# A decoder kernel's first part: the next batch's q, k, v products inside the tail of the attention heads, the residual chain ahead of the rotary work, and five instead of two heads of maxima beside the output products

**Profiler page.** The page is one execution under the profiler, slowest core; times in us unless marked ns, Lnnn a source line. Parts: engine busy times, 40 slices in busy tenths (PEclk is TensorE's granted clock), DMA queues, the critical chain, the costliest instruction groups (busy, mean ns, idle before and its releaser), DMA issues.

```text
span 1542.4 us, 33307 instructions
## 1 busy us (share of the span) xinstructions
PE 1324.1 (86%) x9722; PEld 886.4 (57%) x9723; DVE 1020.8 (66%) x2770; ACT 676.6 (44%) x1310; POOL 652.1 (42%) x1117
## 2 busy tenths in 40 slices
PE   3779888888798887987878799886999999999993
PEld 2336345354363453634535476554888888888883
DVE  7877788779777887788764564433555655555562
ACT  4454654545536536455362565653322323232230
POOL 5251441523515315235051237774355555454551
PEclk9799898998998989989999899998999999999997
DMA  3000302103003021030030435553232322323234
GB/s 133 15 1 14 111 0 69 55 0 123 1 14 110 0 85 38 0 123 0 25 140 14 168 135 131 158 125 124 35 48 48 47 45 48 44 48 48 48 46 124
DMA packets 60621, 97.99 MB, mean 64 GB/s; under 512 B 7583, under 2 KB 51053, under 8 KB 58045
## 3 DMA queue, kind: packets, MB, share of 16 engines
q1 hardware_dynamic: 43533, 76.80, 15.6%
q0 software_dynamic: 17024, 20.53, 8.6%
HBM read 70.11 MB, written 31.60 MB: 66 GB/s over the span
## 4 chain that ended last, share of the span: by engine, by line
PE 46%; issue 21%; DVE 14%; POOL 9%; DMA 4%; ACT 3%; DVEq 1%; POOLq 0%; ACTq 0%; SPq 0%
PE ps L1720 14%; PE ps L1706 13%; PE ps L1453 4%; POOL slot_dram L1303 4%; DMA work_region<-in_wu 3%; PE ps L1419 3%; DVE ps L619 3%; POOL rstd L1214 2%; PE ps L1390 2%; DVE work_region L619 2%; PE ps L1441 2%; PE ps L1639 2%; POOL weights_region L1310 2%; PE ps L1624 1%; PE ps L1694 1%
## 5 line engine op out<-in xcount | busy, mean ns | idle before, releaser
L1196 ACT ACTIVATE work_region<-ps,bup 128x256 f32<-128x256 f32 x312 | 131.0, 471 | 319.8 <-PE ps L1706 316.5
L619 DVE CUSTOM_DVE_ANT_0 ps<-ps,work_region 128x512 f32<-128x512 f32 (+3 forms) x512 | 233.7, 525 | 10.7 <-PE ps L1419 10.6
L1250 POOL TENSOR_SCALAR_AFFINE_SELECT weights_region<-weights_region 128x128 f32<-128x128 f32 x512 | 137.9, 296 | 208.9 <-ACT weights_region L1058 208.5
L1720 PE MATMUL ps<-weights_region,work_region 128*128 x1872 | 218.8, 273 | 5.2 <-issue 1.0
L1706 PE MATMUL ps<-work_region,weights_region 128*128 128x256 f16 x1872 | 212.7, 274 | 1.1 <-DVE work_region L962 1.1
L1058 ACT ACTIVATE weights_region<-ps 128x512 f32<-128x512 f32 (+1 forms) x256 | 166.9, 698 | 88.9 <-PE ps L1441 85.0
L1720 PEld LDWEIGHTS ps<-weights_region,work_region 128*128 128x128 f16 x1872 | 176.8, 98 | 38.3 <-issue 17.1
L1706 PEld LDWEIGHTS ps<-work_region,weights_region 128*128 x1872 | 184.1, 98 | 23.5 <-issue 1.4
L1214 POOL TENSOR_TENSOR rstd<-mv,minus_half 128x1 f32<-128x1 f32 x96 | 61.4, 642 | 266.7 <-DVE mv L513 266.7
L1349 POOL DMA_INDIRECT res_dram<-work_region,g_dest x78 | 134.3, 1722 | 80.1 <-DVE work_region L984 62.2
L1419 PE MATMUL ps<-weights_region 128*128 128x512 f16 (+3 forms) x512 | 135.4, 353 | 31.0 <-DVE work_region L619 29.0
(11 more groups left out here) (150 smaller groups left out, 2071.3 us busy)
## 6 DMA issues: line engine op xcount, KB each, us to landing
work_region<-in_x SPq DMA_DIRECT2D x16, 512.0 KB, 5.6
weights_region<-in_ctx SPq DMA_DIRECT2D x8, 1024.0 KB, 5.6
weights_region<-in_ctxT SPq DMA_DIRECT2D x8, 1024.0 KB, 7.7
work_region<-in_wu SPq DMA_DIRECT2D x8, 1024.0 KB, 7.2
work_region<-in_wd SPq DMA_DIRECT2D x8, 1024.0 KB, 8.9
x_dram<-work_region SPq DMA_DIRECT2D x8, 512.0 KB, 3.0
xh_dram<-work_region SPq DMA_DIRECT2D x8, 512.0 KB, 2.9
xt_dram<-work_region SPq DMA_DIRECT2D x8, 512.0 KB, 3.9
```

What stands on the lines that cost most here:

```text
L619: ins = nc.vector.tensor_tensor_reduce(ps[:, 3 + r, c:c + w], ps[:, 3 + r, c:c + w], mask[:, T - w:T], 1.0, -BIG, ALU.add, ALU.max, mx[:, ...
L1196: nc.scalar.activation(m_gelu[:, q % 2, f % 2, :], ps[:, q, (f % 2) * MB:(f % 2 + 1) * MB], ACT.Gelu, bias=bup[:, bass.ds(e, 1), f:f + 1]. ...
L1250: ins = nc.gpsimd.affine_select(out=v, in_=v, compare_op=ALU.is_ge, fill=0.0, base=0, pattern=[[1, P]], channel_multiplier=-1)
L1720: ins = nc.tensor.matmul(ps[:, 4 + u, i * C:(i + 1) * C], a[:, f, i * P:(i + 1) * P], weights[:, 1, w, bass.ds(e, 1), f * C:(f + 1) * C].r ...
```

**Old kernel.**

| what | before |
|---|---|
| time, median of 3 runs | 1543.36 us (1536.65 to 1546.04) |
| profiled execution, time | 1544.13 us |
| profiled execution, span | 1542.4 us |
| granted TensorE clock, mean | 0.941 |
| TensorE matmul busy | 1324.1 us, 86% |
| VectorE busy | 1020.8 us, 66% |
| ScalarE busy | 676.6 us, 44% |
| GpSimd busy | 652.1 us, 42% |

**Computes.**

```python
def _layernorm(x, eps=1e-05):
    m = jnp.mean(x, axis=-1, keepdims=True); v = jnp.var(x, axis=-1, keepdims=True)
    return (x - m) / jnp.sqrt(v + eps)

def attention(x, W_kqv, W_proj, q_norm_w, k_norm_w):
    k, q, v = to_heads(jnp.split(x @ W_kqv.T, 3, axis=2))
    q = q * cos + rotate_half(q) * sin
    k = k * cos + rotate_half(k) * sin
    q = _rms_norm(q, q_norm_w)        # w * q / (rms(q) + 1e-6)
    k = _rms_norm(k, k_norm_w)
    scores = jnp.einsum('bhtd,bhsd->bhts', q, k) / jnp.sqrt(D)
    att = softmax(jnp.where(causal, -inf, scores))
    return (att @ v) @ W_proj.T

def cross(x, ctx):                     # ctx: 1024 x 256 per batch
    h = x @ ctx.T
    return (gelu(h) * h) @ ctx

x = x + attention(_layernorm(x), ...)
x = x + cross(_layernorm(x), ctx_1024)
x = x + experts(_layernorm(x), ...)    # top 2 of 8 routed experts, and a shared one
```

**Change tried.**

- Order on TensorE: the products of the next batch's first two tiles stand in the queue among the last five heads' transposed scores; `values` of the last group comes directly after, then tile 2, the whole projection and tile 3.
- Order on VectorE: the residual and second norm of all four tiles stand ahead of the rotary normalization of the next batch, which moves into the `hidden` part. Five heads of maxima (before: two) stand among the output products, and maxT of the first group too.
- First norm: x is no longer normalized and transposed on the chip. A transposed x comes from the host's layout by DMA in float32, the mean is taken out of the weights' columns once at the start, the factor 1/std goes into the v copy and into the epsilon of the RMS norm. The q, k, v products are 2 + 2 float32 matmuls a tile; before they were 6 + 6 float16 ones of high and low halves, and four x (2 transposes, copy, subtraction) a batch stood ahead of them.
- Banks: q and k products in banks 3 and 4 (1 and 2 before), v in both halves of bank 5, the hidden products in six banks in place of three, the third norm's transposes in bank 6. The gelu is written into the `act` tile and multiplied there.
- Smaller moves: `xh_low` goes from VectorE to GpSimd, half of the query copy from VectorE to ScalarE.
- DMA: the store of the residual moves into the next batch's loop, and the loads of x, context and residual come after the second group of heads' maxima.

```diff
-        wqkv = carve_k([P, 2, KC, 3 * C], F16)
+        wqkv = carve_k([P, KC, 3 * C], F32)
         wproj = carve_k([P, NG // 2, C], F32)
         x_in = carve_k([P, NT, C], F32)
         xn = carve_k([P, NT, C], F32)
-        xn1 = carve_k([P, NT, C], F32)
...
-        xT = carve_k([P, 2, KC, T], F16)
+        xT = carve_k([P, KC, T], F32)
...
-        HIDDEN_BANK = (0, 3, 4)
-        OUT_BANK = (1, 2, 0, 1)
-        EARLY = 2
-        CUT = 12
+        PROJ_BANK = (0, 1, 2, 0)
+        HIDDEN_BANK = (0, 1, 2, 5, 3, 4, 0, 1)
+        OUT_BANK = (2, 0, 1, 2)
+        EARLY = 5
+        CUT = 11
...
-            def norm1_end(b):
                 for i in range(NT):
-                    dve.wait_ge(rstd1_ready, at(b, NT, i + 1))
-                    normalize(xn1, x_in, i, xn1_ready)
-                    if i + 2 < NT:
-                        moments(x_in, i + 2, "front", front_step, b, FRONT, var1_ready)
-
-            def norm1_low(b, i):
-
-                dve.wait_ge(xT_ready, at(b, NT, i + 1))
-                nc.vector.tensor_tensor(xT[:, 1, :, i * P:(i + 1) * P],
-                                        ps[:, 3 + i % 2, 0:C].rearrange("p (k t) -> p k t", k=KC),
-                                        xT[:, 0, :, i * P:(i + 1) * P], ALU.subtract).then_inc(xT_low_ready, 1)
-
+                    ins = nc.vector.bn_stats(stats1[:, i, :], x_in[:, i, :])
+                link(ins, "front", front_step, b, FRONT)
+                dve.sem_inc(passed, 1)
+                for i in range(NT):
+                    ins = nc.vector.bn_aggr(mv1[:, i, :], stats1[:, i, :])
+                link(ins, "front", front_step, b, FRONT)
+                dve.sem_inc(passed, 1)
+                nc.vector.tensor_scalar(var1[:, 0, :], mv1[:, :, 1], 1e-5, None, ALU.add)
+                nc.vector.tensor_scalar(var1[:, 1, :], mv1[:, :, 1], 1e-5, 1e-12, ALU.add, ALU.mult).then_inc(var1_ready, 1)
...
                 dve.wait_ge(root_ready, at(b, NT, i + 1))
-                link(nc.vector.tensor_scalar(qk_ss[:, u, :], qk_ss[:, u, :], 1e-6, None, ALU.add),
+                if i == 0:
+                    dve.wait_ge(rstd1_ready, at(b, 2, 2))
+                link(nc.vector.tensor_scalar(qk_ss[:, u, :], qk_ss[:, u, :], eps1[:, i:i + 1], None, ALU.add),
                      "front", front_step, b, FRONT)
                 link(nc.vector.reciprocal(qk_ss[:, u, :], qk_ss[:, u, :]), "front", front_step, b, FRONT)
...
-            def xh_low(b, j):
-                dve.wait_ge(xh_hi, at(b, NT, j + 1))
-                nc.vector.tensor_tensor(xh[:, j, C:2 * C], xn[:, j, :], xh[:, j, 0:C], ALU.subtract).then_inc(xh_lo, 1)
...
                 for h in range(0 if before is None else EARLY, H):
                     maxima(b, h)
-                    if before is not None and h - EARLY < 2:
-                        xh_low(before, h - EARLY + 2)
-                    if before is not None and h == HG + 1:
+                    if before is not None and h == EARLY:
+                        norm3(before, 3)
+                    if before is not None and h == 10:
                         router(before)
                     if h == 13:
                         take(b, 0)
@@ -701,31 +702,18 @@
                 n = b + 1
                 divide(b, 0)
                 if more:
-                    norm1_begin(n)
+                    norm1(n)
                 take(b, 1)
-                if more:
-                    norm1_end(n)
                 divide(b, 1)
-                if more:
-                    for i in range(NT):
-                        norm1_low(n, i)
                 take(b, 2)
                 divide(b, 2)
                 if more:
-                    if False:
-                        for i in range(NT):
-                            norm1_low(n, i)
                     rope_in(n, 0)
                 take(b, 3)
                 divide(b, 3)
                 if more:
                     rope_in(n, 1)
-                    rope_inverse(n, 0)
-                    rope_norm(n, 0)
-                    rope_inverse(n, 1)
                 residual1(b, 0)
-                if more:
-                    rope_norm(n, 1)
                 residual1(b, 1)
                 norm2(b, 0)
                 residual1(b, 2)
@@ -734,52 +722,55 @@
                 norm2(b, 2)
                 norm2(b, 3)
                 if more:
-                    aug_low(n, 0)
+                    for i in range(2):
+                        rope_inverse(n, i)
+                        rope_norm(n, i)
                     rope_in(n, 2)
                     rope_in(n, 3)
+                    aug_low(n, 0)
                     rope_inverse(n, 2)
-                    aug_low(n, 1)
-                    rope_norm(n, 2)
-                    rope_inverse(n, 3)
                 for f in range(NF):
                     activate(b, f)
                     if more:
                         if f == 0:
+                            aug_low(n, 1)
+                            rope_inverse(n, 3)
+                        if f == 1:
+                            rope_norm(n, 2)
+                            query_T(n, 0)
+                        if f == 2:
                             rope_norm(n, 3)
-                        if f == 2:
-                            query_T(n, 0)
+                            aug_low(n, 2)
+                        if f == 3:
+                            query_T(n, 1)
                         if f == 4:
-                            aug_low(n, 2)
+                            aug_low(n, 3)
                         if f == 5:
-                            query_T(n, 1)
+                            query_T(n, 2)
                         if f == 6:
-                            aug_low(n, 3)
-                if more:
-                    query_T(n, 2)
+                            query_T(n, 3)
+                if more:
+                    maxima(n, 0)
+                    maxima(n, 1)
                 residual2(b, 0)
                 if more:
-                    query_T(n, 3)
+                    maxima(n, 2)
+                norm3(b, 0)
                 residual2(b, 1)
-                norm3(b, 0)
-                if more:
-                    maxima(n, 0)
+                if more:
+                    maxima(n, 3)
+                norm3(b, 1)
                 residual2(b, 2)
-                norm3(b, 1)
-                xh_low(b, 0)
-                if more:
-                    maxima(n, 1)
+                if more:
+                    maxima(n, 4)
+                norm3(b, 2)
                 residual2(b, 3)
-                norm3(b, 2)
-                xh_low(b, 1)
-                norm3(b, 3)
...
+            def v_out(b, half_of, before):
+
+                if half_of == 0:
+                    sc.wait_ge(rstd1_ready, at(b, 2, 2))
+                    if before is not None:
+                        sc.wait_ge(pv_done, at(before, NG, NG))
+                sc.wait_ge(qkv_done, at(b, NT, 2 * half_of + 2))
+                for z in range(2):
+                    i = 2 * half_of + z
+                    nc.scalar.activation(vaug[:, i, :, 0:D], ps[:, 5, z * C:(z + 1) * C].rearrange("p (h d) -> p h d", d=D),
+                                         ACT.Identity, scale=rstd1[:, i:i + 1]).then_inc(v_ready, 1)
 
...
+            def root1(b):
+
+                pool.wait_ge(var1_ready, at(b, 1, 1))
+                pool.sem_inc(passed, 1)
+                for z, dst in ((0, rstd1), (1, eps1)):
+                    nc.gpsimd.tensor_tensor(dst[:], var1[:, z, :], halves[:, z:z + 1].to_broadcast([P, NT]), ALU.pow).then_inc(rstd1_ready, 1)
...
+            def xh_low(b, j):
+                pool.wait_ge(xh_hi, at(b, NT, j + 1))
+                nc.gpsimd.tensor_tensor(xh[:, j, C:2 * C], xn[:, j, :], xh[:, j, 0:C], ALU.subtract).then_inc(xh_lo, 1)
...
+            def qk(b, i, before, ks):
+                if i == 0 and 0 in ks:
+                    pe.wait_ge(xT_loaded, at(b, 16, 16))
+                if before is not None and i < 2 and 0 in ks:
+                    pe.wait_ge(s1_used, at(before, 3 * H, 3 * H - 2 + i))
+                if i >= 2 and 0 in ks:
+                    pe.wait_ge(cos_ready, at(b, NT, i - 1))
+                for k in ks:
+                    nc.tensor.matmul(ps[:, 3 + i % 2, :], xT[:, k, i * P:(i + 1) * P], wqkv[:, k, 0:2 * C],
+                                     start=(k == 0), stop=(k == KC - 1))
+
+            def v(b, i, before):
+                if before is not None and i == 0:
+                    pe.wait_ge(s1_used, at(before, 3 * H, 3 * H))
                 if i >= 2:
-                    pe.wait_ge(xT_low_ready, at(b, NT, i - 1))
+                    pe.wait_ge(v_ready, at(b, NT, 2))
                 for k in range(KC):
-                    ins = nc.tensor.transpose(ps[:, 3 + i % 2, k * P:(k + 1) * P], xn1[:, i, k * P:(k + 1) * P], ident[:])
-                ins.then_inc(tr1_done, 1)
-
-            def qkv(b, i):
-                u = i % 2
```

(190 more changed lines are left out.)

182 lines of the change are left out of this document (91 added, 91 removed).

**Forecast.** TensorE and VectorE queues holding each other up by turns were taken as the bound, with TensorE's 86 us plus 2 a floor; 6 + 5 + 3 - 4 - 4 = 6 us a batch at best, 5 taken over seven turns, gave 1505 us (1475 to 1532).

**After the run.** Run time went down by 0.71%.

The changed kernel takes 1533.47 us (median of 20 runs, 1523.67 to 1538.53), the kernel before 1543.56 us beside it: ratio 0.9929, 95% interval 0.9916 to 0.9943. It is faster by 0.7%, some 10 us, where 38 us were forecast. The profiled execution has a span of 1532.7 us at a mean granted clock of 0.949; TensorE's matmuls are busy 1323.8 us, VectorE 951.5 us (69 us less than before), ScalarE 697.3 us (21 us more), GpSimd 668.3 us.

The account below looks back on a forecast made before the run.

Parts of the forecast that it names:

- 14 and 8 us were forecast: Per batch: 6 us (start of heads), 5 (tail) and 3 (residual chain) saved; 4 (hidden stage) and 4 (output stage) paid back.
- Start of the heads: Transposed scores wait for four heads of maxima and their DMA; three heads fewer there, 2.1 us each, save about 6 us.
- Tail of the heads: Last transposed scores to first projection, 10.7 us: transposes and their wait go, two tiles' products fill gaps; 5 us saved.
- Residual chain ahead of the rotary work: First projection to hidden products, 13.2 us: residual chain without rotary work in it saves 3 us more.
- Hidden stage: Some 8 us of VectorE rotary work ahead of activations, first scores wait for last query copy: 4 us of new stalls.
- Output stage: Three more heads of scores and maxima; VectorE fills about 17 us beside TensorE's 16 to 19: 3 to 4 us longer.
- A few us saved at the simpler start of the kernel: Start of the kernel: a few us saved, on top of 35 us for seven turns.
- The sum of the forecast: Per batch: 6 + 5 + 3 - 4 - 4 = 6 us at best; 5 us taken for each of seven turns.

**Why the prediction was wrong, and what made the difference.**

The main cause of the measured outcome: a batch gained 14 us in three places and gave 13 us back in three others, where 14 and 8 us were forecast. The change was forecast at 38 us and brought 10 us, since two of the things given back were not sized rightly: a DMA burst ahead of the rows of maxima, for which the forecast had no term, and ScalarE's work in the hidden stage, where a copy moved onto it cost 2.3 us a batch. With the loads of x issued earlier the kernel took 1512.9 us, with the copy moved back 1517.6 us, with both 1494.2 us, against 1533.5 us for the change as it was made. Point by point:

- **Start of the heads, forecast 6 us saved a batch.** Right. The stretch from the last output product to the first transposed scores fell from 11.9 to 3.8 us. With only two heads of maxima beside the output products again it rose to 10.2 us and the kernel took 1568 us, 2.3% above the changed one: 6.4 us are those of the three heads, and where the other 1.7 us come from was not taken apart. This is the largest gain of the change.
- **Tail of the heads, forecast 5 us saved.** This step failed. The stretch behind the last transposed scores did shrink, by 2.5 us: TensorE is now busy in it from end to end, with two tiles' float32 products of 2.7 us each and the last group's `values` of 2.3 us. But the heads' stage before it, which the forecast left out, grew by 3 to 6 us a batch, 26.5 us in six batches. The forecast looked at TensorE's and VectorE's queues there and not at the DMA queue, though the change puts the loads of x and transposed x (1 MB) behind the residual and the context (2.5 MB), all just ahead of the 2 KB rows that the transposed scores of the third group of four heads need. The rows took 7.3 us and TensorE waited 2.6 to 4.3 us for them; in some batches a stretch at the lower clock level followed (granted clock 0.56 over 485 to 491 us). With the loads of x moved ahead of that burst the heads' stage fell to 33.5 us in every inner batch, 20.9 us less in sum, and the kernel to 0.9808 of the one before. The float32 products among the last heads cost little: of the 1 us a batch by which that stage is still longer than before the change, 0.8 us are lost ahead of the first such product. What causes those 0.8 us no run shows. The Trainium skill, page "DMA: Bandwidth & Descriptors", section "Queues, rings and completion order", says that each DMA engine takes the descriptors of one ring in order. The trace agrees in that the 2 KB landed 7.3 us after issue behind 3.5 MB issued 2.6 us and more ahead, while they had landed within 4.5 us behind 2.5 MB issued 4.4 us and more ahead; no run separates the order in the queue from the full DMA engines (share 0.98 and 1.06).
- **Residual chain ahead of the rotary work, forecast 3 us saved.** Right: the projection stage fell from 13.2 to 9.7 us. With the rotary normalization of two tiles put back ahead of the residuals it took 12.6 to 12.8 us, and the kernel 1548.9 us.
- **Hidden stage, forecast 4 us paid back in new stalls.** Mis-sized, and for the wrong reason. It grew by 7.2 us (17.9 to 25.2). Some 1.4 us are work that moved in from the output stage (one group of transposes, one head of scores), 2.5 us are longer waits of TensorE (3.3 against 0.8 us), and some 3 us are half the granted clock (1.2 GHz) in two pieces. The forecast put the stalls on VectorE's rotary work; but with 2.9 us of that taken out of the stage it still took 23.4 to 25.4 us, 0.6 us less on average. VectorE's work in the stage had grown by 2.4 us, ScalarE's by 8.8 us: it was busy 20.4 of 25.1 us, 11.6 of 17.9 us before, and TensorE waited 2.9 us for its key copy, which stands behind a query copy of 1.0 us that the change moved there. With that copy back on VectorE the stage took 22.9 us in every batch.

  The first piece at half clock cost nothing: batches of the changed kernel that started at full clock took the same 25.2 us, as did the kernel with two filler products in the gaps before the stage (5.41 us in place of 7.11 for the first three products, kernel at 0.9918 of the one before against 0.9929). The second piece, behind the wait for ScalarE, cost some 1.1 us: batches without it took 24.1 us. The Trainium skill, page "TensorE: Matmul & The Clock Gate", section "What's actually happening", has it that "the default state is throttled, and activity releases the throttle"; the trace agrees in so far as the start was at full clock in seven of seven batches with the gaps filled and in two of seven without, but it was so in five of seven where only loads had been moved, so that this stays open.

  With the copy moved back the stage is still 4.9 us longer than before the change: 1.4 us of moved work and 3.4 us of waits (4.2 against 0.8 us), which no run took apart.
- **Output stage, forecast 4 us longer.** Too much: 1.2 us. The five heads of maxima fitted beside the output products, with VectorE busy 14.6 of 17.3 us.
- **A few us saved at the simpler start of the kernel.** Wrong in sign. The stretch before the first transposed scores grew from 59.3 to 63.9 us, and the whole first batch by 7.0 us. The trace shows TensorE's products for the weights' column means, 5.5 us, ahead of the first q, k, v product, which starts at 16.2 us in place of 14.3; no run tested this.

The sum of the forecast was 5 to 6 us a batch. Measured were about 0 to 2.5 us in the inner batches, 7.9 us in the last, which has no next batch's work in it, and a first batch 7 us longer. With both losses taken out a batch takes 95.1 us, 6.7 us less than before, and the kernel 1494.2 us where 1505 were forecast. That this comes near the forecast is partly luck, as errors of the terms cancel: the start gave 2 us more and the projection 1 us more than forecast, and the output stage cost 2 us less; the tail gave 2.5 us less, the hidden stage cost 1 us more, and the heads' stage cost 1.2 us that were not in the sum.

**What to carry to other kernels.**

When an order is tightened by a few microseconds, list every queue that feeds it, the DMA queue too: a 2 KB transfer on the critical path must not be issued behind megabytes that are needed much later. Work moved off one engine is only free if the engine that takes it isn't the one that ends the next stage's waits; read that from the stage, where ScalarE was busy 81% although its share of the whole span is 45%. Before counting a piece at half clock as a loss, look at what TensorE waits for next: ahead of a wait for ScalarE the 1.7 us lost to it cost nothing here, behind that wait about as much cost 1.1 us.

**What the hardware showed that was not expected.**

- A copy from PSUM on ScalarE cost the same with half the partitions: 1.01 us for 64x1024 and 1.01 us for 128x1024 float16. Splitting the query copy by partitions took 0.7 us from VectorE and put 1.0 us on ScalarE. The rows, in the hidden stage of the changed kernel:

```profile
322.50 1.01 ACT L1038 COPY weights_region<-ps 64x1024 f16<-64x1024 f16 x1 [1.34 <-PE ps L1417]
323.51 1.01 ACT L1040 COPY weights_region<-ps 128x1024 f16<-128x1024 f16 x1
```

- The lower clock level moved. Before the change the granted clock was 0.50 at 257 to 265 us, at the start of the heads, where TensorE had been busy 1.45 of 4 us (251 to 255 us); after it the start of the heads in the batch read ran at 1.00, and the half clock came in the hidden stage, behind a projection stage of 9.7 us with TensorE busy 7.6 us. But it did not come there each time: behind the same 9.7 us the hidden stage began at half clock in four of the six inner batches and at full clock in two, and with the copy moved back (9.4 us, TensorE busy 7.5 us) at half clock in one of six. What decides between them is not shown.
- The waits for the row of maxima were of 2.6 to 4.3 us in batches whose instructions and loads are the same.
